# Two attention stages with more buffers between the engines and new static instruction orders

**Profiler page.** One profiled execution on the slowest core, in us unless ns is written; L12 is line 12 of the kernel. 1 busy time (PEld: TensorE's weight loads), 2 busy tenths in 40 slices (PEclk: granted clock), 3 DMA queues, 4 the chain that ended last, 5 costly groups with the idle time before them and its releaser, 6 DMA issues. The chain is left out here.

```text
span 2188.3 us, 47052 instructions
## 1 busy us (share of the span) xinstructions
PE 1697.9 (78%) x18662; PEld 853.0 (39%) x18662; DVE 1381.5 (63%) x3468; ACT 929.3 (42%) x1331; POOL 780.0 (36%) x1016
## 2 busy tenths in 40 slices
PE   0766695687787744999658888888888839999998
PEld 0523363455555522444224444444444312222322
DVE  1455576577777723666568887888878325665664
ACT  0033310344444411555226666666656514444443
POOL 0022224577777632343243333333333012222221
PEclk9877797689888876999859998999889859999999
DMA  1000001555555411121033332333323010000000
GB/s 39 1 0 0 0 34 66 152 148 159 151 150 159 140 36 25 31 49 35 25 112 102 103 103 79 95 103 103 96 78 102 22 36 20 20 20 20 30 15 15
DMA packets 166633, 146.15 MB, mean 67 GB/s; under 512 B 92127, under 2 KB 145554, under 8 KB 166418
## 3 DMA queue, kind: packets, MB, share of 16 engines
q1 hardware_dynamic: 157202, 133.69, 21.5%
q0 software_dynamic: 9216, 9.50, 1.5%
HBM read 70.72 MB, written 71.31 MB: 65 GB/s over the span
## 5 line engine op out<-in xcount | busy, mean ns | idle before, releaser
L931 ACT ACTIVATE a_pr<-a_t 128x1024 f32<-128x1024 f32 x256 | 262.3, 1024 | 186.6 <-PE a_t L1029 100.2
L829 DVE TENSOR_REDUCE a_mx<-a_s 128x4 f32<-128x1024 f32 x256 | 311.0, 1221 | 17.8 <-PE a_s L997 13.2
L2411 DVE TENSOR_TENSOR f_act<-f_act,f_pg 128x1024 f32<-128x1024 f32 x128 | 156.1, 1220 | 130.0 <-ACT f_act L2466 104.6
L1062 PE MATMUL a_o<-a_pr,a_va 128*32 128x256 f32 x2048 | 162.3, 441 | 66.8 <-DVE a_hout L862 58.4
L2466 ACT ACTIVATE f_act<-f_ph,f_b 128x1024 f32<-128x1024 f32 x128 | 139.5, 1116 | 64.1 <-PE f_ph L2531 64.0
L2531 PE MATMUL f_ph<-f_xT,f_w 64*128 64x512 f32 x512 | 148.1, 656 | 0.0
L2055 DVE SCALAR_TENSOR_TENSOR f_g<-f_pl,f_nt,f_gate 128x512 f32<-128x512 f32 x128 | 90.2, 746 | 89.9 <-PE f_pl L2143 89.9
L2556 PE MATMUL f_py<-f_act,f_w 128*64 128x512 f32 x512 | 139.0, 621 | 0.4 <-DVE f_act L2411 0.4
L1319 DVE TENSOR_TENSOR a_s<-a_s,a_biasS 128x1024 f32<-128x1024 f32 x64 | 78.7, 1229 | 82.4 <-PE a_s L1534 82.4
L2095 ACT ACTIVATE f_h<-f_pl,f_t,f_s 128x512 f32<-128x512 f32 x128 | 92.8, 775 | 74.3 <-PE f_pl L2131 74.3
L997 PE MATMUL a_s<-a_kst,a_qst 48*128 48x256 bf16 x1024 | 106.9, 290 | 16.3 <-DMA a_qst<-slots 8.2
(11 more groups left out here) (419 smaller groups left out, 3652.4 us busy)
## 6 DMA issues: line engine op xcount, KB each, us to landing
slots<-a_parts SPq DMA_DIRECT2D x128, 192.0 KB, 4.2
a_kst<-slots SPq DMA_DIRECT2D x128, 192.0 KB
a_qst<-slots SPq DMA_DIRECT2D x128, 192.0 KB
slots<-a_parts SPq DMA_DIRECT2D x128, 128.0 KB, 4.1
slots<-a_parts SPq DMA_DIRECT2D x128, 64.0 KB, 3.7
f_hin<-h_attn SPq DMA_DIRECT2D x32, 256.0 KB, 3.2
h_tower<-lg SPq DMA_DIRECT2D x16, 256.0 KB, 2.0
a_hin<-h_tower POOLq DMA_DIRECT2D x32, 128.0 KB, 5.9
```

Source lines behind the costliest of these rows:

```text
L829: nc.vector.tensor_reduce(mx[g % 2][:, t, :, 2 * c:2 * c + 2], f, AX.X, ALU.max) \
L931: nc.scalar.activation(pr[g % 2][:, s, :, :].rearrange("p h n -> p (h n)"), banks(tchunk), ACT.Exp).then_inc(sem("p"), 1)
L1062: last = nc.tensor.matmul(ob[32 * j:32 * j + 32, c * NU:(c + 1) * NU], va[p % 4][:, 2 * (g % 2) + t, h, :], pr[g % 2][:, 2 * t + c, j, :], ...
L2411: nc.vector.tensor_tensor(act2[e % 2][:, :, :], act1[e % 2][:, :, :], pg[:, :, :], ALU.mult) \
```

**Timings so far.**

| quantity | before |
|---|---|
| median of 3 runs | 2198.71 us (2185.91 to 2199.95) |
| profiled execution | 2190.16 us, span 2188.3 us |
| PE busy | 1697.9 us (78%) |
| DVE busy | 1381.5 us (63%) |
| ACT busy | 929.3 us (42%) |
| POOL busy | 780.0 us (36%) |
| first attention, first to last residual add | 428.5 to 796.0 us |
| second attention, first to last residual add | 1155.0 to 1753.2 us |

**Computes.**

```python
# first attention (8 heads of 8 channels)
attn = jnp.einsum('bnhqd,bnhkd->bnhqk', q, k) * SCALE
attn = attn + rel_bias[rel_idx]
attn = jax.nn.softmax(attn, axis=-1)
out = jnp.einsum('bnhqk,bnhkd->bnhqd', attn, v)
...
out = jnp.einsum('bnwc,oc->bnwo', out, w_proj) + b_proj
# second attention
attn = jnp.einsum('bnhd,bmhd->bhnm', q * scale, k)
...
attn = jax.nn.softmax(attn + bias[None], axis=-1)
out = jnp.einsum('bhnm,bmhd->bnhd', attn, v).reshape(Bw, Nw, Cd)
return out @ proj_w + proj_b
```

**Change tried.** The second attention gets four output buffers `hout` in place of two; the residual add and the store count with four. The first attention gets four stacks `qst` and `kst` in place of three and five value buffers `va` in place of four; the waits that guard them count accordingly, and its front (turn, project, split, copy) runs up to three units ahead of the score matmuls in place of two. Both cyclic orders are written anew.

```diff
 ORDER1 = {
-    "PE": (("S2", 1, -2), ("T2", 0, -3), ("O2", 1, -4), ("v", None, 0), ("S3", 1, -2), ("O4", 1, -4),
...
-    "DVE": (("moments", None, 2), ("finish", 1, -3), ("split", 1, -1), ("M0", 0, 0), ("M1", 0, 0), ("M2", 0, 0),
-        ("divide", 0, -2), ("M3", 0, 0), ("M0", 1, 0), ("finish", 0, -2), ("rest", None, 2), ("M1", 1, 0),
-        ("stats", None, 3), ("M2", 1, 0), ("divide", 1, -2), ("split", 0, 0), ("M3", 1, 0)),
...
-    "POOL": (("keep", None, -2), ("insert", 1, -3), ("lo", None, 0), ("load", None, 2), ("norm", None, 1),
-        ("insert", 0, -2)),
-    "SP": (("spread0", None, 1), ("spread1", None, 1), ("spread2", None, 1), ("store", 1, -4),
-        ("fetch_k", None, 1), ("fetch_q", None, 1), ("store", 0, -2)),
...
+    "DVE": (("M3", 1, -2), ("finish", 1, -4), ("split", 1, -2), ("M0", 0, -1), ("M1", 0, -1), ("M2", 0, -1),
+        ("divide", 0, -3), ("M3", 0, -1), ("M0", 1, -1), ("finish", 0, -3), ("split", 0, -1), ("M1", 1, -1),
+        ("rest", None, 1), ("stats", None, 2), ("M2", 1, -1), ("divide", 1, -3), ("moments", None, 2)),
...
+    "POOL": (("insert", 0, -6), ("lo", None, -3), ("load", None, -1), ("keep", None, -4), ("norm", None, -2),
+        ("insert", 1, -5)),
+    "SP": (("spread0", None, -2), ("spread1", None, -2), ("spread2", None, -2), ("store", 1, -6),
+        ("fetch_k", None, -2), ("fetch_q", None, -2), ("store", 0, -6)),
 }
...
-        hres, hout = sb("hres", 3, [P, T, V]), sb("hout", 2, [P, Q, V])
+        hres, hout = sb("hres", 3, [P, T, V]), sb("hout", 4, [P, Q, V])
...
-                    if g >= 2:
-                        dve.wait_ge(sem(f"stored{u}"), 16 * (g // 2))
-                    nc.vector.tensor_tensor(hout[u][:, :, :].rearrange("p t e -> p (t e)"), ob[:, P:2 * P],
+                    if g >= 4:
+                        dve.wait_ge(sem(f"stored{g % 4}"), 16 * (g // 4))
+                    nc.vector.tensor_tensor(hout[g % 4][:, :, :].rearrange("p t e -> p (t e)"), ob[:, P:2 * P],
...
 ORDER0 = {
-    "PE": (("S1", None, -4), ("V0", None, -6), ("V1", None, -6), ("T0", None, -5), ("v", None, -2),
-        ("O2", None, -6), ("T1", None, -5), ("turn_max", None, -4), ("S0", None, -3), ("O4", None, -6),
-        ("turn", None, -1), ("O6", None, -6), ("project", None, -1)),
...
-    "SP": (("spread0", None, -2), ("store", None, -7), ("spread1", None, -2), ("spread2", None, -2),
-        ("fetch_k", None, -2), ("fetch_q", None, -2)),
+    "PE": (("V0", None, -6), ("V1", None, -6), ("project", None, -1), ("O2", None, -6), ("T0", None, -5),
+        ("v", None, -1), ("S0", None, -3), ("O4", None, -6), ("T1", None, -5), ("turn_max", None, -4),
+        ("O6", None, -6), ("S1", None, -3), ("turn", None, 0)),
...
+    "SP": (("spread1", None, 0), ("spread2", None, 0), ("fetch_k", None, 0), ("fetch_q", None, 0),
+        ("store", None, -6), ("spread0", None, 1)),
 }
...
-        qst, kst = sb("qst", 3, [P, NA, NTP], BF16), sb("kst", 3, [P, NA, NTP], BF16)
-        va = sb("va", 4, [P, Z, 2, HEADS, VW])
+        qst, kst = sb("qst", 4, [P, NA, NTP], BF16), sb("kst", 4, [P, NA, NTP], BF16)
+        va = sb("va", 5, [P, Z, 2, HEADS, VW])
...
-                        if p < 3:
-                            sp.wait_ge(sem("ones"), 3)
+                        if p < 4:
+                            sp.wait_ge(sem("ones"), 4)
                         else:
-                            sp.wait_ge(sem("t_ps"), Z * (p - 2))
+                            sp.wait_ge(sem("t_ps"), Z * (p - 3))
```

More of the change, by code:

```diff
@@ L617 @@
 ORDER1 = {
[6 rows of a table removed]
-    "DVE": (("moments", None, 2), ("finish", 1, -3), ("split", 1, -1), ("M0", 0, 0), ("M1", 0, 0), ("M2", 0, 0),
-        ("divide", 0, -2), ("M3", 0, 0), ("M0", 1, 0), ("finish", 0, -2), ("rest", None, 2), ("M1", 1, 0),
-        ("stats", None, 3), ("M2", 1, 0), ("divide", 1, -2), ("split", 0, 0), ("M3", 1, 0)),
[4 rows of a table removed]
-    "POOL": (("keep", None, -2), ("insert", 1, -3), ("lo", None, 0), ("load", None, 2), ("norm", None, 1),
-        ("insert", 0, -2)),
-    "SP": (("spread0", None, 1), ("spread1", None, 1), ("spread2", None, 1), ("store", 1, -4),
-        ("fetch_k", None, 1), ("fetch_q", None, 1), ("store", 0, -2)),
[8 rows of a table added]
+        ("rest", None, 1), ("stats", None, 2), ("M2", 1, -1), ("divide", 1, -3), ("moments", None, 2)),
+    "ACT": (("part0", None, 0), ("E1", 0, -3), ("O1", 1, -4), ("E2", 0, -3), ("mid", None, 0), ("O5", 1, -4),
+        ("copy_v", None, 0), ("E3", 0, -3), ("copy_max", 0, -2), ("E0", 1, -3), ("copy_max", 1, -2),
+        ("E1", 1, -3), ("O1", 0, -3), ("E2", 1, -3), ("copy_turned", None, 1), ("O5", 0, -3), ("E3", 1, -3),
+        ("E0", 0, -2)),
+    "POOL": (("insert", 0, -6), ("lo", None, -3), ("load", None, -1), ("keep", None, -4), ("norm", None, -2),
+        ("insert", 1, -5)),
+    "SP": (("spread0", None, -2), ("spread1", None, -2), ("spread2", None, -2), ("store", 1, -6),
+        ("fetch_k", None, -2), ("fetch_q", None, -2), ("store", 0, -6)),
 }
@@ L727, in store @@
                     sp.wait_ge(sem("hout"), g + 1)
-                    sp.dma_start(ho_v[g], hout[g % 2][:, :, :]).then_inc(sem(f"stored{g % 2}"), 16)
+                    sp.dma_start(ho_v[g], hout[g % 4][:, :, :]).then_inc(sem(f"stored{g % 4}"), 16)
                 in_order(ORDER1["SP"], {"spread0": spread(0), "spread1": spread(1), "spread2": spread(2),
                                         "fetch_q": fetch(0), "fetch_k": fetch(1), "store": store}, NPR)
-                for u in range(2):
-                    sp.wait_ge(sem(f"stored{u}"), 16 * NPR)
+                for u in range(4):
+                    sp.wait_ge(sem(f"stored{u}"), 8 * NPR)
             @block.gpsimd
@@ L1096 @@
 ORDER0 = {
-    "PE": (("S1", None, -4), ("V0", None, -6), ("V1", None, -6), ("T0", None, -5), ("v", None, -2),
-        ("O2", None, -6), ("T1", None, -5), ("turn_max", None, -4), ("S0", None, -3), ("O4", None, -6),
-        ("turn", None, -1), ("O6", None, -6), ("project", None, -1)),
[L1100 to L1106, removed]
-    "SP": (("spread0", None, -2), ("store", None, -7), ("spread1", None, -2), ("spread2", None, -2),
-        ("fetch_k", None, -2), ("fetch_q", None, -2)),
[3 rows of a table added]
+    "DVE": (("stats", None, 0), ("moments", None, 0), ("M0", None, -3), ("tmoments", None, -7),
+        ("finish", None, -6), ("M1", None, -3), ("tstats", None, -6), ("split", None, -3), ("rest", None, 0),
+        ("divide", None, -5)),
+    "ACT": (("copy_v", None, -2), ("O5", None, -7), ("copy_max", None, -5), ("E1", None, -6),
+        ("copy_turned", None, -1), ("O1", None, -6), ("part0", None, -1), ("mid", None, -1), ("E0", None, -5)),
+    "POOL": (("lo", None, -1), ("norm", None, 0), ("insert", None, -4), ("keep", None, -3), ("load", None, 1),
+        ("tally", None, -7)),
+    "SP": (("spread1", None, 0), ("spread2", None, 0), ("fetch_k", None, 0), ("fetch_q", None, 0),
+        ("store", None, -6), ("spread0", None, 1)),
 }
@@ L1175, in stage @@
                         if r == 0 and p >= 2:
-                            sp.wait_ge(sem(f"stack{(p - 2) % 3}"), 64 * ((p - 2) // 3 + 1))
+                            sp.wait_ge(sem(f"stack{(p - 2) % 4}"), 64 * ((p - 2) // 4 + 1))
                         for qk in range(2):
@@ L1189, in stage @@
                         sp.wait_ge(sem(f"slots{p % 2}"), 96 * (p // 2 + 1))
-                        if p < 3:
-                            sp.wait_ge(sem("ones"), 3)
+                        if p < 4:
+                            sp.wait_ge(sem("ones"), 4)
                         else:
-                            sp.wait_ge(sem("t_ps"), Z * (p - 2))
+                            sp.wait_ge(sem("t_ps"), Z * (p - 3))
                         for q in range(2):
-                            sp.dma_start(dst[p % 3][64 * q:64 * q + QR, :, :],
+                            sp.dma_start(dst[p % 4][64 * q:64 * q + QR, :, :],
                                          slots[p % 2, qk, :, 32 * q:32 * q + 32, :]
-                                         .rearrange("n (d a) t -> n d (a t)", a=NA)).then_inc(sem(f"stack{p % 3}"), 16)
+                                         .rearrange("n (d a) t -> n d (a t)", a=NA)).then_inc(sem(f"stack{p % 4}"), 16)
                     return stage
@@ L1252, in insert @@
                     for q in range(2):
-                        pool.dma_start(qst[p % 3][64 * q + QR:64 * q + TR, :, :],
+                        pool.dma_start(qst[p % 4][64 * q + QR:64 * q + TR, :, :],
                                        mT[p % 2][q * HEADS:(q + 1) * HEADS, :]).then_inc(sem(f"max{p % 2}"), 16)
@@ L1274, in _ @@
                 pool.wait_ge(sem("feat0"), 1)
-                for u in range(3):
+                for u in range(4):
                     nc.gpsimd.memset(kst[u][:, :, :], 1.0).then_inc(sem("ones"), 1)
@@ L1387, in tally_moments @@
                         .then_inc(sem("tvar"), 1)
-                for u in range(4):
+                for u in range(5):
```

(20 more changed lines are left out.)

**Estimate beforehand.** The prediction took the late store to hold the second attention, with TensorE and VectorE nearly full after, and SyncE's round to bound the first: 2198.7 - 48 - 0 = about 2150 us, 8 times in 10 between 2115 and 2190.

**Effect.** Run time went down by 3.2%.

The kernel after takes 2124.32 us (median of four, 2122.34 to 2128.64), against 2198.64 us before: ratio 0.9677, 95% interval 0.9639 to 0.9716, 74 us less. The forecast was 2150 us, with a range of 2115 to 2190. The profiled execution of after has a span of 2126.8 us (before 2188.3 us).

The account below looks back on a forecast made before the run.

Parts of the forecast that it names:

- The main cause: Second attention: VectorE's residual add waits 70.3 us for a late store; four output buffers should end that wait.
- The size of that gain: Second attention: at most 32 x 2.6 = 83 us from the ended store wait, of which 48 us was taken.
- this discount: Second attention: TensorE, busy 260.14 of 300 us, allows at most 13%; new small waits leave somewhat over half, 48 us.
- No gain in the first attention: First attention: SyncE's queue round of 12.4 us sets the unit; more buffers and the new order leave it, 0 us.
- The rival: Second attention: GpSimd's new order makes TensorE wait for the inserted maxima, time near 2195 us; within 1% overall 0.21.

**Why the prediction was right, and what it sized wrongly.**

**The main cause, forecast and shown.** In the second attention VectorE's residual add waited 70.3 us in all for the store of its output buffer, because SyncE issued the odd block's store (a unit is two blocks, each with its own store) behind the six copies of a later unit. Four output buffers took that wait away. With them as the only edit the whole took 2110.3 us in place of 2198.0 (ratio 0.960, 0.957 to 0.963), and the stage, from its first to its last residual add, shrank from 598.2 to 516.6 us. The second attention's new orders without the buffers made the kernel slower, 2221.3 us, with 102.2 us of the wait. And with two buffers, but the odd store moved ahead of the copies, it took 2109.7 us with 13.9 us of the wait left. So it was the late store, not the number of buffers as such, that cost the time.

**The size of that gain was too low.** The forecast took 48 us, somewhat over half of 32 units x 2.6 us = 83 us. The 83 was itself too much, since only 27 adds waited, 70.3 us in the whole stage. For the rest it reasoned that TensorE, 87% busy, could shorten the stage by 13% at most and that new small waits would take much of the gain. The term that failed is this discount: the buffers alone shortened the stage by 81.6 us, 13.6%, more than the wait that they removed. Few new waits came: with the buffers alone TensorE's wait for the add fell from 57.4 to 11.1 us, and VectorE was busy 288 of 300 us (246 before). And other waits shrank too: VectorE's waits for TensorE in front of the maxima and of the division fell from 38.7 to 25.3 us. TensorE's busy time was no fixed floor. For the stage's 5769 matmuls it was 516.0 us before and 483.9 us with the buffers alone; the granted clock over the stage rose from 0.92 to 0.99, and a value matmul went from 442 to 388 ns on average. Where the store's wait stayed, under the new orders with two buffers, the clock stayed at 0.90. So the stall cost time twice, by itself and by the slower matmuls behind it; how much of the 81.6 us is the clock's no run separates.

**The new orders' share was not forecast.** The forecast put no cost on them. The whole change, 2124.3 us, is 14 us above the four buffers alone, although the first attention's part is in it. The forecast therefore came nearer than its terms deserved: the gain was under-sized by some 40 us (88 in place of 48), and a loss of 14 us or somewhat more was missing. Where the loss comes from stays open. In the kernel after one small VectorE operation a unit runs beside two of GpSimd, so that it takes 680 ns on average in place of 175; putting it ahead of the residual add that releases GpSimd took this away, but only 6 us off the time, with intervals that overlap. The other lead is that score matmuls wait longer for their stacks: 17 to 25 us in the stage in the four kernels with the second attention's new orders, 5 to 12 us in the four with the old ones. Under the new orders SyncE also waits, 41 to 53 us in all, for the part of the split queries and keys that ScalarE writes, before it can copy it; under the old ones it never does. No run isolated this.

**No gain in the first attention: right.** The forecast held that a unit there is one round of SyncE's queue (fetches, a store, six copies, and some 2.6 us until the copies land), which more buffers leave alone. That part alone gave a ratio of 0.9983 (0.9959 to 1.0007). TensorE's wait for the score stacks, 56.0 us before in 290 us of that stage, was gone in the kernel after, and 57.6 us of waiting for the inserted maxima stood in its place. Reordering SyncE alone did shorten the stage: with the store and the next copies ahead of the fetches the whole took 2107.2 us, 17 us below the kernel after. That is less than the 30 to 60 us expected of it. The fetches' wait for the copies to land was gone, but the next copies now waited 67.8 us for an earlier fetch.

**The rival did not come true.** The forecast's strongest way to no gain was that GpSimd's new order, with the odd block's maxima inserted first, would make TensorE wait for that transfer. In the second attention after, that wait is 0.7 us in all (1070 to 1692 us):

```profile
PE a_t L1029 <- DMA a_qst<-a_mT: 0.7, 1, 0.7
```

**What to carry to other kernels.**

When an engine waits for the store of a buffer, ask first when that store was issued. In a queue that issues strictly in order a store is late by what stands ahead of it; here moving one entry ahead of six copies did as much as doubling the buffers (2109.7 and 2110.3 us). The length of a wait is not the most that its removal can give: 70.3 us of waiting cost the stage 81.6 us, and TensorE's clock was lower while it lasted. Where a stage's unit is as long as one round of a single queue, look at the round's order before buffers elsewhere, which here gave nothing that could be measured, and look for the next wait inside the round. When buffers and a new order come together, measure each alone, since here one paid for the other.

**What was not expected of the hardware.**

A VectorE operation of 128x16 elements, 0.175 us by itself, took 1.40 us when two GpSimd operations of 0.73 and 0.61 us ran at its side, and ended 0.09 us after the second of them. With the operation moved to where GpSimd is not released just before it, the mean was 175 ns. VectorE's maxima, which read PSUM, never took longer than 1.23 us in the kernel after, also beside a GpSimd operation. The Trainium skill, in "SBUF — State Buffer", section "SBUF: two separate sides", says that VectorE and GpSimd share a port pair as an exclusive lock, which also holds for a VectorE operation with two SBUF inputs against a GpSimd operation that reads SBUF. The trace agrees in kind, with the 1.40 us above; here the wait lasted over two GpSimd operations, not one.

TensorE's granted clock in the second attention was 0.90 to 0.93 of full speed in the kernels that waited for the store, and 0.99 to 1.00 in those that hardly did. It fell to 1.2 GHz behind a stall of TensorE: after 2.04 us of standing still, sixteen value matmuls took 1.93 us in place of 1.07. On average a value matmul took 442 ns in the kernel before and 388 ns in the kernel after.
